# The second block of each expert, one weight piece behind the first instead of two

## The chip, the cores and the metric

The program runs on all 8 cores of one Trainium2 chip. A core has a matrix engine (TensorE, PE in the rows), a vector engine (DVE), a scalar engine (ACT), GpSimd (POOL) and SyncE (SP), and 16 DMA engines that move data between HBM and the on-chip buffer. The metric is the device time of the slowest core, in microseconds. The cores do not talk to each other: two of them share a sequence of 2048 tokens, and each computes the output of 1024.

## The reference

One transformer layer, attention and a mixture of experts side by side on the same normalised input:

```python
xn = _layernorm(x)                                   # x: (4, 2048, 2048)
# attention: 16 heads of 128, causal
q, k, v = split(xn @ W_qkv.T)
q, k = rms_norm(rope(q)), rms_norm(rope(k))
attn = softmax(where(causal, q @ k.T / sqrt(128), -1e9)) @ v
# experts: top 4 of 32 for each token
w, i = top_k(softmax(xn @ gate), 4); w = w / w.sum()
g, u = split(xn @ gate_up_proj[e])                   # 2048 -> 2 x 768
y[e] = (u * silu(g)) @ down_proj[e]                  # 768 -> 2048
out = x + attn @ W_o.T + sum_e(w_e * y[e])
```

The weights of the 32 experts are float32: 2048 x 1536 and 768 x 2048 values each. Every core reads all of them.

## The kernel before

**Pieces and blocks.** Each expert's weights are cut into 6 pieces of 128 x 6144 values (`NPC`, `PW`): pieces 0 to 3 are gate and up (a quarter of the columns each), 4 and 5 are down (half of the output columns each). A DMA from GpSimd loads a piece and converts it to bf16 in one of 5 buffers (`ring`, `NR = 5`); piece n of the 192 goes to buffer n % 5. A block is 128 tokens for one expert. Each expert e has two: m = 2e, which always uses the expert's own pieces, and x = 2e + 1, which holds either the expert's tokens beyond 128 or those of another, overfull expert. In the second case x needs other weights: after m has used a piece, `load_other` (L1287) issues an indirect DMA that writes the other expert's piece into the same buffer by the row numbers in `widx`; where x belongs to the same expert, all its row numbers lie beyond `bounds_check` and it copies nothing, but it is issued and raises its semaphore `rx_in` all the same.

**Steps.** An expert's work is a list of steps: TX (transpose the gathered tokens, `pe_tx`), GU i (`pe_gu`, L612, 16 matmuls on piece i), HT (transpose the hidden values, `pe_ht`), DN i (`pe_dn`, L634, 12 matmuls on piece 4 + i). `expert_steps` writes out their order over all experts; `schedule` puts one attention step behind each of them except TX (none behind the first 12 and the last 8, and none after some of the Q steps). Attention runs head by head: 8 steps with the projections of q and k (Q, QP, QS), 12 with scores and weighted sums (S), one SF; behind the later S steps of an odd head stand 8 steps of the v projection for the next two heads. All engines walk the same list `SCHED`, each doing its part.

**What each step waits for.** `pe_piece_in` (L604): block m waits for the load of its piece (`r_in`), block x for `load_other` of its piece (`rx_in`). GpSimd's part of a GU or DN step (L1373 to L1385) waits until TensorE has finished it, then issues

```python
                if u % 2 == 0:
                    load_other(gpsimd, piece)
                elif piece + NR < NE * NPC:
                    load_piece(gpsimd, piece + NR)
```

so the load of piece n + 5 is issued when x has used piece n. GpSimd also issues, on the same DMA queue, the gather of each block's tokens (`gather_x`), the scatter of each half of its output (`scatter_y`, which must land before `yb` of that half is written again by the next block, L764 and L1158) and the loads of the attention's weights (`load_w`). After the last expert step come 32 steps of the output projection W (L579) and the sums over each token's four expert outputs, read back by SyncE (L1416).

In the text, m0 to m5 and x0 to x5 are the steps of the two blocks on pieces 0 to 5 of an expert, L(n) is the load of piece n, and O(n) the `load_other` of piece n.

Of the kernel before, what the change touches and what calls it, by code (L numbers as in the profile page):

```python
# [26 lines left out]
NB = 2 * NE  # L27
# [52 lines left out]
def piece_step(b, i):  # L80
    return ("GU", b, i) if i < 4 else ("DN", b, i - 4)


def expert_steps():

    out = [("TX", 0, 0)]
    for e in range(NE):
        m, x = 2 * e, 2 * e + 1
        out.append(piece_step(m, 0))
        if e > 0:  # L90
            out += [("HT", m - 1, 0), piece_step(m - 1, 4)]
        out.append(piece_step(m, 1))
        if e > 0:
            out.append(piece_step(m - 1, 5))
        out += [("TX", x, 0), piece_step(m, 2), piece_step(x, 0), piece_step(m, 3), piece_step(x, 1),
                ("HT", m, 0), piece_step(m, 4), piece_step(x, 2)]
        if e + 1 < NE:
            out.append(("TX", m + 2, 0))
        out += [piece_step(m, 5), piece_step(x, 3)]
    return out + [("HT", NB - 1, 0), piece_step(NB - 1, 4), piece_step(NB - 1, 5)]  # L100


LATE_LN = 13
# [14 lines left out]
def schedule():  # L118


    att, exp, wo = attention_steps(), expert_steps(), output_steps()
    every = [i for i, st in enumerate(exp) if st[0] != "TX"]
    slots = every[HOLD:-SPARE]
    out, pos, rest = list(att[:LEAD]), LEAD, False
    for i, st in enumerate(exp):
        out.append(st)
        if st in LN_BEHIND:
            out.append(("LN", LN_BEHIND[st], 0))
        if i in slots and not rest and pos < len(att):
            out.append(att[pos])  # L130
            rest = rests_after(att[pos])
            pos += 1
        elif i in slots:
            rest = False
    assert pos == len(att)
    return out + wo
# [1407 lines left out]
```

How the kernel before makes its waits and increments, by code:

```python
    def m_read(engine, *key):  # L419
        bank, n = MU[key]
        engine.wait_ge(m_free[bank], n + 1)
# [1 line left out]
    def a_filled(engine, *key):  # L423
        engine.wait_ge(a_full[AU[key][0]], AF_COUNT[key])
# [1 line left out]
    def a_read(engine, *key):  # L426
        bank, n = AU[key]
        engine.wait_ge(a_free[bank], n + 1)
# [1 line left out]
    def v_filled(engine, p, tt):  # L430
        if p == 0:
            a_filled(engine, "V", p, tt)
        else:
            bank, n = MU["V", p, tt]
            engine.wait_ge(m_full[bank], n + 1)
# [1 line left out]
    def v_all_read(engine, p):  # L437
        for bank in range(4):
            uses = [n for b, n in (MU["V", p, tt] for tt in range(NTS // 2)) if b == bank]
            if uses:
                engine.wait_ge(m_free[bank], max(uses) + 1)
# [5 lines left out]
    def pe_ln(tensor, i):  # L447
        tensor.wait_ge(ln_out, i + 1)
        for half in range(2):
            bank, n = MU["LN", i, half]
            if n:
                tensor.wait_ge(m_free[bank], n)
            for k in range(8):
                tr = tensor.transpose(out=PMb[bank][:, k * P:(k + 1) * P],
                                      in_=xn_tmp[tmp_of(i)][:, (8 * half + k) * P:(8 * half + k + 1) * P],
                                      identity=identb[:])
            tr.then_inc(m_full[bank], 1)
# [8 lines left out]
    def pe_logits(tensor, tb):  # L466
        if tb == 0:
            tensor.wait_ge(gate_in, 16)
        pe_x_ready(tensor, tb)
        if tb >= 4:
            tensor.wait_ge(rt_top, tb - 3)
# [433 lines left out]
    def route_top4(vector):  # L905
        vector.wait_ge(rt_in, 32)
        vector.drain()
```

## Time and profile before

| | |
|---|---|
| median of 3 runs (lowest, highest) | 2446.39 us (2444.17, 2446.92) |
| the profiled execution | 2446.01 us |
| its span, slowest core (core 0) | 2444.4 us |
| spans of the 8 cores | 2409.4 to 2444.4 us |
| PE busy | 2094.5 us (86%) |
| DVE, ACT, POOL busy | 940.9, 977.7, 548.0 us |
| moved by DMA | 466.64 MB, 191 GB/s on average |
| TensorE clock granted, mean of core 0 | 0.947 |

The profiled execution took 2446.01 us, of which the span from the first to the last instruction is 2444.4 us. Core 0, the slowest, is the one shown. Until about 105 us the core normalises and routes; the expert steps with attention between them run from 105.5 us to 2260 us; the last 184 us are the output projection, the sums and the stores. The page's DMA row gives, in 40 slices of 61 us, how busy the 16 DMA engines were, in tenths; the windows give the same as a share. A share can be a little above 1, since packets of a DMA engine overlap. In a timeline row the bracket at the end says how long the engine was idle before the instruction and what ended it.

### The profile page before, as it was taken

The page shows a single profiled execution, that of the slowest core. Times are in us where ns is not written, and L with a number is a line of the kernel's source. Part 1 is how long each engine was busy: PE and PEld are TensorE (multiplying, and loading weights), DVE is VectorE, ACT ScalarE, POOL GpSimd, SP SyncE. Part 2 cuts the span into 40 slices and gives each one's busy share as a digit, 9 for nine tenths or more (in the row PEclk, how much of TensorE's full clock was granted, in tenths as well). Part 3 has the DMA queues.
Part 4 walks back from the last instruction along what each step waited for, and adds up shares of the span by engine and source line. Part 5 has one row for each costly group of instructions (what it writes and reads, how often), then busy time and mean ns, then how long its engine had stood idle before and what let it go on. Part 6 is the DMA issues. An engine that isn't in the chain of part 4 may idle for free.

```text
span 2444.4 us, 39783 instructions; the slowest of 8 cores (2409.4 to 2444.4 us)
## 1 busy us (share of the span) xinstructions
PE 2094.5 (86%) x12717; PEld 1204.2 (49%) x12905; DVE 940.9 (38%) x2004; ACT 977.7 (40%) x1949; POOL 548.0 (22%) x645
## 2 busy tenths in 40 slices
PE   3679799988898899888997899898998998888790
PEld 3445446644564457444654466445644574444340
DVE  7614342333324332434243423342243424342187
ACT  6614444353434443444344444444353434442000
POOL 0112222222222222222222122222222222222100
PEclk9889999999999999999999999999999999998895
DMA  8899999999999999999999999999999999999999
GB/s 281 196 187 176 181 172 179 172 178 175 181 180 182 180 170 178 176 183 181 168 178 179 180 182 174 183 179 178 180 184 176 179 179 182 182 181 235 250 294 309
DMA packets 107928, 466.64 MB, mean 191 GB/s; under 512 B 49744, under 2 KB 52432, under 8 KB 78160
## 3 DMA queue, kind: packets, MB, share of 16 engines
q0 software_dynamic: 92304, 386.20, 89.6%
q1 hardware_dynamic: 10256, 63.97, 8.1%
q10 hardware_dynamic: 5168, 13.92, 1.5%
q8 instruction: 113, 1.85, 0.3%
q14 instruction: 87, 0.71, 0.1%
HBM read 1371.56 MB, written 82.31 MB: 595 GB/s over the span
## 4 chain that ended last, share of the span: by engine, by line
PE 60%; DMA 24%; DVE 5%; issue 4%; ACT 3%; DVEq 2%; ACTq 1%; POOL 0%; SPq 0%; POOLq 0%
PE PM L620 21%; DMA ring<-wall 18%; PE PA L540 12%; PE PM L642 11%; PE PM L508 8%; DMA y4b<-y_scr 3%; DMA wend<-watt 2%; PE PM L599 1%; PE PA L560 1%; DVE resid L1176 1%; PE PA L575 1%; PE PA L558 1%; DMA ring<-wall,widx 1%; ACT sl L756 1%; PE PA L516 1%
## 5 line engine op out<-in xcount | busy, mean ns | idle before, releaser
L620 PE MATMUL PM<-ring,xT 128*128 128x384 bf16 x4096 | 729.2, 333 | 61.2 <-DMA ring<-wall 50.3
L620 PEld LDWEIGHTS PM<-ring,xT 128*128 128x128 bf16 x4096 | 403.6, 100 | 345.3 <-issue 93.4
L642 PE MATMUL PM<-ring,hT 128*128 128x512 bf16 x1465 | 384.7, 414 | 56.0 <-DVE hT L1265 22.0
L1289 POOL DMA_INDIRECT ring<-wall,widx x192 | 196.2, 1022 | 750.9 <-PE PM L620 365.2
L540 PE MATMUL PA<-xnT,wring 128*128 128x512 bf16 x1495 | 342.7, 379 | 2.2 <-issue 0.2
L754 ACT ACTIVATE sl<-gs 128x192 f32<-128x192 f32 x256 | 92.9, 363 | 592.7 <-DVE gs L1142 568.2
L642 PEld LDWEIGHTS PM<-ring,hT 128*128 128x128 bf16 x1536 | 156.6, 104 | 251.9 <-issue 117.7
L1149 DVE TENSOR_TENSOR gs<-gs,sl 128x192 f32<-128x192 f32 x256 | 91.6, 358 | 419.4 <-ACT sl L758 380.2
L1142 DVE TENSOR_SCALAR gs<-PM 128x192 f32<-128x192 f32 x256 | 91.2, 356 | 414.5 <-PE PM L620 402.4
L1283 POOL DMA_DIRECT2D ring<-wall x190 | 107.1, 564 | 631.3 <-PE PM L642 293.8
L540 PEld LDWEIGHTS PA<-xnT,wring 128*128 128x128 bf16 x1536 | 150.2, 98 | 178.4 <-issue 0.6
L736 ACT ACTIVATE attnT<-PA 128x512 bf16<-128x512 f32 (+3 forms) x384 | 165.7, 482 | 132.2 <-PE PA L575 131.7
L508 PE MATMUL PM<-wring,xnT 128*128 128x256 bf16 x1792 | 204.8, 273 | 0.0
L1159 DVE COPY yb<-PM 128x512 f32<-128x512 f32 x128 | 88.3, 690 | 286.8 <-PE PM L642 280.6
L508 PEld LDWEIGHTS PM<-wring,xnT 128*128 128x128 bf16 x1792 | 174.8, 98 | 25.1 <-issue 0.3
L1306 POOL DMA_INDIRECT y_scr<-yb,tabS x128 | 138.8, 1084 | 71.9 <-issue 48.3
L558 PE MATMUL PA<-attnT,vbuf 128*128 128x512 bf16 (+3 forms) x357 | 111.0, 324 | 42.0 <-DVE attnT L1127 23.9
L756 ACT ACTIVATE sl<-sl,fconst_sb 128x192 f32<-128x192 f32 x256 | 116.3, 454 | 17.8
L560 PE MATMUL PA<-attnT,onesb2d 128*128 128x512 bf16 (+3 forms) x384 | 121.3, 329 | 1.9 <-DVE attnT L1127 0.5
L765 ACT COPY yb<-PM 128x512 f32<-128x512 f32 x128 | 75.1, 586 | 115.0 <-PE PM L642 111.1
L1094 DVE TENSOR_TENSOR qa<-q_sb,rope_sb 128x512 f32<-128x512 bf16 x96 | 66.4, 692 | 122.3 <-ACT q_sb L725 119.9
L575 PE MATMUL PA<-qf,kf 128*128 128x512 bf16 (+3 forms) x373 | 93.7, 331 | 17.2 <-DVE kf L1110 9.1
(148 smaller groups left out, 1986.8 us busy)
## 6 DMA issues: line engine op xcount, KB each, us to landing
ring<-wall POOLq DMA_DIRECT2D x190, 1536.0 KB
y4b<-y_scr SPq DMA_DIRECT2D x15, 2048.0 KB, 19.3
wring<-watt POOLq DMA_DIRECT2D x56, 512.0 KB
xstage<-x_tiles SPq DMA_DIRECT2D x16, 1024.0 KB, 19.4
resid<-x_tiles SPq DMA_DIRECT2D x1, 8192.0 KB, 49.9
out<-resid ACTq DMA_DIRECT2D x15, 512.0 KB, 20.1
xn_scr<-xn_tmp ACTq DMA_DIRECT2D x8, 512.0 KB, 27.5
wend<-watt POOLq DMA_DIRECT2D x8, 512.0 KB, 38.0
```

The lines of the kernel that those rows point to most:

```text
L508: mm = tensor.matmul(out=held[bank][:, s * 256:(s + 1) * 256], lhsT=xcols(k, (2 * tt + s) * P, P), rhs=wring[(w0 + k // 8) % NW][:, (k % 8 ...
L540: mm = tensor.matmul(out=PA[bank][:], lhsT=wring[w % NW][:, k * HD:(k + 1) * HD], rhs=xcols(k, tg * 512, 512), start=(k == 0), stop=(k == ...
L558: tensor.matmul(out=PA[ab][:, c0:512], lhsT=vbuf[:, kt * 256 + (h % 2) * P: kt * 256 + (h % 2 + 1) * P], rhs=attnT[t % 4][:, c0:512], star ...
L560: tensor.matmul(out=PA[db][:, c0:512], lhsT=onesb2d[:], rhs=attnT[t % 4][:, c0:512], start=first, stop=last, skip_group_check=True).then_i ...
L575: tensor.matmul(out=PA[bank][:, c0:512], lhsT=kf[:, kt * P:(kt + 1) * P], rhs=qf[:, g * 512 + c0:(g + 1) * 512], start=True, stop=True, sk ...
L620: mm = tensor.matmul(out=PM[bank][:, 0:384], lhsT=xT[b % 2][:, k * P:(k + 1) * P], rhs=buf[:, k * 384:(k + 1) * 384], start=(k == 0), stop ...
L642: mm = tensor.matmul(out=PM[bank][:], lhsT=hT[:, j * P:(j + 1) * P], rhs=buf[:, j * 1024 + c * 512: j * 1024 + (c + 1) * 512], start=(j == ...
L736: scalar.activation(out=attnT[t % 4][:, c0:512], in_=PA[bank][:, c0:512], func=AF.Exp).then_inc(a_free[bank], 1)
L756: scalar.activation(out=s[:], in_=s[:], func=AF.Ln, bias=fconst[:, 4:5])
L1283: gpsimd.dma_start(out=ring[n % NR][:], in_=wall_d[n * P:(n + 1) * P, :].rearrange("(b a) f -> a b f", a=16)).then_inc(r_in[n % NR], 16)
L1289: gpsimd.indirect_dma_start(out=ring[n % NR][:], out_offset=None, in_=wall_d[:], in_offset=bass.IndirectOffsetOnAxis(ap=widx[:, i * 33 + e ...
L1306: gpsimd.indirect_dma_start(out=y4_d[i][:], out_offset=bass.IndirectOffsetOnAxis(ap=tabS[:, NB + b:NB + b + 1], axis=0), in_=yb[i][:], in_ ...
```

## The change

Between the two blocks of an expert the order of the steps changes. Before, x works two pieces behind m: m2 x0 m3 x1 m4 x2 m5 x3, and x4 and x5 come behind m0 and m1 of the next expert. After, it works one piece behind: m1 x0 m2 x1 m3 x2 m4 x3 m5 x4, and x5 comes behind m0 of the next expert. From m's step on a piece to x's step on it are now three steps instead of five. Nothing else is changed; the number of steps, instructions and DMAs stays the same. The changed kernel is 3 lines shorter, so that L620 of before is L617 of after.

```diff
@@ -88,16 +88,13 @@
         m, x = 2 * e, 2 * e + 1
         out.append(piece_step(m, 0))
         if e > 0:
-            out += [("HT", m - 1, 0), piece_step(m - 1, 4)]
-        out.append(piece_step(m, 1))
-        if e > 0:
             out.append(piece_step(m - 1, 5))
-        out += [("TX", x, 0), piece_step(m, 2), piece_step(x, 0), piece_step(m, 3), piece_step(x, 1),
-                ("HT", m, 0), piece_step(m, 4), piece_step(x, 2)]
+        out += [("TX", x, 0), piece_step(m, 1), piece_step(x, 0), piece_step(m, 2), piece_step(x, 1),
+                piece_step(m, 3), piece_step(x, 2), ("HT", m, 0), piece_step(m, 4)]
         if e + 1 < NE:
             out.append(("TX", m + 2, 0))
-        out += [piece_step(m, 5), piece_step(x, 3)]
-    return out + [("HT", NB - 1, 0), piece_step(NB - 1, 4), piece_step(NB - 1, 5)]
+        out += [piece_step(x, 3), piece_step(m, 5), ("HT", x, 0), piece_step(x, 4)]
+    return out + [piece_step(NB - 1, 5)]
```

First place: GpSimd's queue of DMAs, in a stretch early in the expert stage. `ring_45` to `ring_49` are the five buffers; `ring<-wall` is the load of a new piece, issued when x is done with the old one in that buffer, and `ring<-wall,widx` is `load_other`, issued when m is done with the piece. Before:

```order
L1289 DMA ring_46<-wall,widx 128x6144
L1283 DMA ring_49<-wall 128x1x6144
L1289 DMA ring_47<-wall,widx 128x6144
L1283 DMA ring_45<-wall 128x1x6144
L1289 DMA ring_48<-wall,widx 128x6144
L1306 DMA y_scr<-yb_74,tabS 4096x1024
L1283 DMA ring_46<-wall 128x1x6144
```

After:

```order
L1286 DMA ring_45<-wall,widx 128x6144
L1280 DMA ring_49<-wall 128x1x6144
L1286 DMA ring_46<-wall,widx 128x6144
L1280 DMA ring_45<-wall 128x1x6144
L1286 DMA ring_47<-wall,widx 128x6144
L1280 DMA ring_46<-wall 128x1x6144
L1286 DMA ring_48<-wall,widx 128x6144
```

Between `load_other` of buffer 46 and the row that tells of x's step on it (`ring_46<-wall`) stood two other loads; now there is one. And `load_other` of buffer 46 stood ahead of the load into buffer 49, and now stands right behind it.

Second place: TensorE at the end of the last expert (L630 is HT, `hb_77` of block m and `hb_78` of block x; L620 is GU, L642 DN; `ring_46` holds the last piece of all). Before:

```order
L630 MATMUL PM<-identb,hb_77 128x128 x6
L642 MATMUL PM<-ring_45,hT 128x512 x12
L620 MATMUL PM<-ring_48,xT_73 128x384 x16
L642 MATMUL PM<-ring_46,hT 128x512 x12
L620 MATMUL PM<-ring_49,xT_73 128x384 x16
L630 MATMUL PM<-identb,hb_78 128x128 x6
L642 MATMUL PM<-ring_45,hT 128x512 x12
L642 MATMUL PM<-ring_46,hT 128x512 x12
```

After:

```order
L617 MATMUL PM<-ring_48,xT_73 128x384 x16
L627 MATMUL PM<-identb,hb_77 128x128 x6
L639 MATMUL PM<-ring_45,hT 128x512 x12
L617 MATMUL PM<-ring_49,xT_73 128x384 x16
L639 MATMUL PM<-ring_46,hT 128x512 x12
L627 MATMUL PM<-identb,hb_78 128x128 x6
L639 MATMUL PM<-ring_45,hT 128x512 x12
L639 MATMUL PM<-ring_46,hT 128x512 x12
```

x's step on piece 2 (`ring_48,xT_73`) stood behind DN 4 of m and now stands ahead of HT of m; x's step on piece 3 (`ring_49,xT_73`) stood behind m's step on the last piece and now stands ahead of it. The last piece itself (`ring_46,hT`, its first row) is the fourth step in the one list and the fifth in the other.

Third place: GpSimd's DMAs around the load of the last piece, `L1278 DMA ring_46` before and `L1275 DMA ring_46` after (the last two loads go by an indirect DMA as well; `ring_48` holds piece 2 of the last expert). Before:

```order
L1289 DMA ring_47<-wall,widx 128x6144
L1278 DMA ring_45<-wall,widx 128x6144
L1306 DMA y_scr<-yb_75,tabS 4096x1024
L1289 DMA ring_48<-wall,widx 128x6144
L1278 DMA ring_46<-wall,widx 128x6144
L1289 DMA ring_49<-wall,widx 128x6144
```

After:

```order
L1286 DMA ring_47<-wall,widx 128x6144
L1275 DMA ring_46<-wall,widx 128x6144
L1286 DMA ring_48<-wall,widx 128x6144
L1286 DMA ring_49<-wall,widx 128x6144
L1286 DMA ring_45<-wall,widx 128x6144
```

`load_other` of piece 2 (`ring_48`) was issued ahead of the last load and is now issued behind it.

## Rows read from the trace of the kernel before

**Rows 1.** The page of before: span, busy engines, DMA busy by slice, queue q0.

```profile
span 2444.4 us, 39783 instructions; the slowest of 8 cores (2409.4 to 2444.4 us)
PE 2094.5 (86%) x12717; PEld 1204.2 (49%) x12905; DVE 940.9 (38%) x2004; ACT 977.7 (40%) x1949; POOL 548.0 (22%) x645
...
DMA  8899999999999999999999999999999999999999
...
q0 software_dynamic: 92304, 386.20, 89.6%
```

**Rows 2.** Busy time in windows, one attention stage each.

```profile
core 0: us, PE busy (x) PEld busy (x) DVE busy (x) ACT busy (x) POOL busy (x), PEclk, DMA share, GB/s
363.00:460.00 97.00, 92.37 (x652) 61.74 (x661) 24.37 (x65) 36.34 (x78) 25.71 (x30) 0.98 0.97 175
515.00:568.00 53.00, 44.78 (x273) 25.06 (x279) 17.07 (x49) 25.81 (x58) 13.65 (x16) 0.97 1.02 178
568.00:624.00 56.00, 49.19 (x262) 25.34 (x265) 25.79 (x48) 23.91 (x45) 13.96 (x16) 0.97 0.95 179
828.00:880.00 52.00, 49.06 (x275) 25.64 (x279) 25.91 (x47) 24.68 (x45) 15.78 (x18) 1.00 0.96 171
1138.00:1241.00 103.00, 95.05 (x657) 62.77 (x664) 24.10 (x67) 37.04 (x80) 24.07 (x28) 0.95 0.96 172
1404.00:1495.00 91.00, 89.64 (x654) 61.21 (x660) 25.01 (x68) 37.62 (x83) 24.12 (x28) 1.00 1.01 178
```

**Rows 3.** TensorE's waits: waiting line, releaser, us in total, times, longest.

```profile
PE PM L620 <- DMA ring<-wall: 50.3, 21, 5.7
...
PE PM L642 <- DMA ring<-wall: 20.9, 8, 6.1
```

**Rows 4.** Timeline of GpSimd, 1292 to 1350 us: start, us, line, idle before.

```profile
1306.90 0.57 POOL L1283 DMA_DIRECT2D ring<-wall  x1 [0.59 <-PE PM L620]
...
1315.96 0.57 POOL L1283 DMA_DIRECT2D ring<-wall  x1 [1.50 <-PE PM L620]
1322.72 1.04 POOL L1289 DMA_INDIRECT ring<-wall,widx  x1 [6.18 <-PE PM L620]
1329.15 0.56 POOL L1283 DMA_DIRECT2D ring<-wall  x1 [5.39 <-PE PM L642]
```

**Rows 5.** Timeline of TensorE, 1309 to 1332 us.

```profile
1319.18 2.76 PE L620 MATMUL PM<-ring,xT 128*128 128x384 bf16 x16 [2.62 <-DMA ring<-wall]
```

**Rows 6.** Timeline of GpSimd, 84 to 170 us.

```profile
116.01 1.19 POOL L1295 DMA_DIRECT2D wring<-watt  x2
...
124.42 1.02 POOL L1289 DMA_INDIRECT ring<-wall,widx  x1 [3.39 <-PE PM L620]
127.71 0.57 POOL L1283 DMA_DIRECT2D ring<-wall  x1 [2.27 <-PE PM L620]
```

**Rows 7.** Timeline of TensorE, 105 to 160 us.

```profile
139.92 4.35 PE L642 MATMUL PM<-ring,hT 128*128 128x512 bf16 x11 [6.10 <-DMA ring<-wall]
...
147.67 4.09 PE L620 MATMUL PM<-ring,xT 128*128 128x384 bf16 x16 [3.40 <-DMA ring<-wall,widx]
```

**Rows 8.** Chain that ended last, 2150 to 2300 us: start, us, what.

```profile
2220.03 21.66 DMA ring<-wall,widx
```

**Rows 9.** Timeline of TensorE, 2170 to 2300 us, the last expert's end.

```profile
2241.93 4.44 PE L642 MATMUL PM<-ring,hT 128*128 128x512 bf16 x12 [3.16 <-DMA ring<-wall,widx]
2246.20 2.77 PE L620 MATMUL PM<-ring,xT 128*128 128x384 bf16 x16
2252.09 0.49 PE L630 MATMUL PM<-identb,hb 128*128 128x128 bf16 x6 [3.12 <-DVE hb L1151]
2253.89 6.39 PE L642 MATMUL PM<-ring,hT 128*128 128x512 bf16 x23 [1.30 <-DVE hT L1265]
```

**Rows 10.** Timeline of all engines, 2240 to 2262 us.

```profile
2248.47 1.01 POOL L1306 DMA_INDIRECT y_scr<-yb,tabS  x1 [0.30 <-issue]
...
2260.84 0.59 ACT L765 COPY yb<-PM 128x512 f32<-128x512 f32 x1 [3.89 <-DMA y_scr<-yb,tabS]
```

## The prediction

> **What bounds the kernel now.** I read the page first, then the busy time by attention stage, TensorE's waits, and last the timelines of the two engines that hand the ring buffers to each other, GpSimd and TensorE. The reader is to see in the page that TensorE is busy for 86% of the span while the DMA engines are busy for 90% or more of every slice from the third to the last, with most of that time in GpSimd's queue q0 [rows 1]. In the expert stage both are near full: the windows show TensorE busy 84 to 99% and DMA shares of 0.95 to 1.02 [rows 2]. TensorE's waits for a piece are few, 50.3 + 20.9 = 71.2 us in 29 waits [rows 3]. So the stream of loads sets the pace, and TensorE is only a little faster. The pace is (2220.03 - 127.71) / 186 = 11.25 us a piece: the row at 127.71 is the load of piece 5 [rows 6], the one at 2220.03 that of piece 191 [rows 8].
>
> The two are not balanced in each stage. In the S steps of an even head (515 to 568 us) TensorE is busy for 44.8 of 53 us, at a DMA share of 1.02: it waits for pieces there. In the S and V steps of an odd head it is busy for 92.4 of 97, 95.1 of 103 and 89.6 of 91 us, and in Q steps for 49.1 of 52: there it hardly keeps up, and the DMA share falls to 0.97, 0.96, 0.96 and 0.95 in four of the five stretches shown [rows 2]. What carries the stream over a slow stage is the lead, the work already queued on the DMA engines when TensorE gives the next buffer free. It is won in the S steps of the even heads and used up in the roughly 200 us of Q, S with V, and Q that follow; with 16 heads this happens 8 times.
>
> **The change part by part.** Instructions and DMAs are the same in number and size, so their own cost changes by 0. What changes is who waits for whom, in three places.
>
> *The lead.* Its largest size is read where TensorE waits for a piece. At 1319.18 m starts a step whose load has just landed [rows 5]. The loads issued at 1306.90 and 1315.96 stand in the queue, and the next is issued at 1329.15, when x is done [rows 4], 9.97 us after m's start. Two pieces take 2 x 11.25 = 22.5 us, so the queue could have gone without that issue for 22.5 - 10.0 = 12.5 us more.
>
> After the change the first thing held up is x, not m. O(n) copies nothing, but it stands in q0 behind the loads issued before it, and now L(n+3) is issued right ahead of it (first place in the order). The trace has one such wait: x2 of the first expert starts at 147.67, released by its `load_other` [rows 7], which was issued at 124.42 [rows 6]. That is about 23 us for a DMA without data. Of what was in the queue ahead of it, piece 4 was there at 139.92 [rows 7], and two loads of attention weights (116.01) followed it [rows 6]. So it landed in its turn. By the Trainium skill, "DMA: Bandwidth & Descriptors", section "Queues, rings and completion order", data descriptors carry no barrier and completion is not FIFO per issuing engine, so one could expect an empty DMA to be told at once, and the sum would lose its lead term; the same section says that the semaphore's increment lands only after every earlier write of that DMA engine, and the row at 147.67 agrees with this second half.
>
> So in the new order x on piece n starts when L(n+3) has landed. At that moment one load, L(n+4), is queued, and L(n+5) is issued once x is done: 3.54 us after a GU step's start, as from 1319.18 to GpSimd's next row at 1322.72 [rows 4, 5]. The largest lead is then 11.25 - 3.5 = 7.7 us, 4.8 us less than now. That the ring buffer comes free a piece earlier does not show in it, since x cannot run ahead of the queue. Each of the 8 cycles can lose up to 4.8 us of stream, 38 us in all, where the lead is fully used up; where some is left over it loses less. The DMA share says where it is used up: in the 4 stretches with 0.95 to 0.97 (they lie in four different cycles) the queue already ran thin, so I charge them in full, 4 x 4.8 = 19 us. The other four I charge at a quarter, 5 us: a choice, since a share such as the 1.01 of 1404 to 1495 us does not tell how much was left. Sum 24 us; bounds 0 and 38.
>
> *Waits and the clock.* x will wait often but shortly. Where TensorE had been idle for 2.62 us the 16 matmuls took 2.76 us [rows 5]; after 3.40 us idle they took 4.09 us [rows 7], so a long wait costs 1.3 us more. Such waits lie where TensorE is ahead anyway, and I take 0 for them; if one in each cycle reached a slow stage, 8 x 1.3 = 11 us, which I keep for the upper end.
>
> *The output buffers.* m4 and x4 write the same `yb` and now lie three steps apart instead of five, as do m5 and x5. A scatter issued at 2248.47 let the next copy go at 2260.84, 12.4 us later [rows 10]. Three steps with attention between are about 1.5 x 11.25 = 17 us, so this is covered, and it is dear only if cover is gone: behind ACT's copy wait the exponentials of attention. I take 0 here, up to 10 us for the range.
>
> *The end.* No attention steps stand in the last 8 places, and the last load lands at 2220.03 + 21.66 = 2241.69 [rows 8]. Before, m5, x3, HT, x4, x5 follow it, from 2241.93 to 2253.89 + 6.39 = 2260.28, 18.35 us [rows 9]. After, `load_other` of piece 2 is issued behind the last load (third place), so x2 waits for that landing too, and behind it come HT, m4, x3, m5, HT, x4, x5. With the prices of rows 9 this is x2 at the slow first-step price 4.44, HT and its copy 0.49 + 1.30, three steps at 2.77 (8.3), 0.35 of what is left of the 3.12 wait once m5 covers the rest, then 0.49 + 1.30 + 6.39: 23.1 us, 4.7 more. There is a second path: x5's copy waits for the scatter of m5. It was 2241.93 + 4.44, then 2.1 us to the scatter's issue and 12.4 to the copy, 2260.84 [rows 9, 10]; m5 now ends 14.5 us after the landing instead of 4.4, so this path grows by 10 us. The loads of the output projection's weights are queued behind the last scatter, so the shift reaches the end. Between 4.7 and 10 I take 8, nearer to the second, because that path already ends last now.
>
> *A gain.* In a slow stage the earlier issue could refill the queue. What is there to win is the dips: 0.03 x 97 + 0.05 x 56 + 0.04 x 52 + 0.04 x 103 = 12 us [rows 2]. I take 0, because a lead cut to 7.7 us works against it, and keep -12 as the lower bound.
>
> Sum: 0 + 24 + 0 + 0 + 8 + 0 = +32 us on the profiled execution's own 2446.0 us (span 2444.4, 1.6 around it), which is 0.4 us under the median shown. Forecast: 2478 us.
>
> **The rivals.**
>
> *Faster: the empty DMA does not hold x back.* If `rx_in` rises on its own, L(n+5) is issued one piece earlier relative to m, the dips close and the end does not grow: 2446 - 12 = 2434 us. For it: in most of the stage no row shows such a wait at all. Against it: before, m waits for a later load than O(n) is queued behind, so it could hardly show, and where it could, it did [rows 7].
>
> *No change: the lead is never used up.* The dips could be short moments between transfers, not an empty queue. Then the shorter lead costs nothing, and the end costs at most what is not made up by loads that run faster late: 2446 to 2451 us, say 2449. For it: TensorE is idle for 4.6 of 97 us even in a slow stage [rows 2]. Against it: the shares in the four stretches lie under those of all other windows shown.
>
> *Much slower: the margin is spent more than once a cycle.* A cycle has two Q stages and one S stage with V; if each of these 24 stretches starts from a lead already at its cap and uses it up, the loss is 24 x 4.8 = 115 us; if two in three do, 77 us: 2446 + 77 + 8 = 2531 us. It decides from the point where TensorE's share in those stretches, 0.88 to 0.99 now [rows 2], leaves it no chance to win the lead back. Against it: in three of the five shown the share is below 0.95, so TensorE wins some of it back inside the stretch.
>
> **How the numbers follow.** Likeliest case 0.68, own range 2460 (end 4.7, two cycles in full 10) to 2505 (lead 38, clock 11, end 10). Faster rival 0.11, no change 0.12, much slower 0.09. The range goes from 2438, which leaves most of the faster rival out, to 2510: about 2 in 10 are outside. This kernel's measurement can tell about 0.2%, 5 us, from no change. Faster by more than that 0.11, within it 0.12, slower 0.77.
>
> **What would show it.** In the profile after: TensorE's waits of L617 and L639 on `DMA ring<-wall,widx` rise from one or two to dozens and take over from those on `ring<-wall`; the DMA share falls below 0.97 in Q stages and in S stages with V; TensorE's share in the S steps of even heads rises little, since it waits there as before; from the last landing to the last L639 it takes 22 to 29 us instead of 18.6. The forecast is wrong if x's steps start without a wait while loads issued before their `load_other` are still under way; if the DMA shares of the slow stages stay at 0.95 to 1.0 although the waits moved, the lead term is too large; and if the pace of 11.25 us a piece is kept and the span is still longer, only the end was right.

## The result, and the profile after

| | before | after |
|---|---|---|
| median of 4 runs (lowest, highest) | 2446.59 us (2444.17, 2446.92) | 2516.60 us (2507.65, 2638.95) |
| the profiled execution | 2446.01 us | 2516.63 us |
| its span, slowest core | 2444.4 us (core 0) | 2515.1 us (core 6) |
| TensorE clock granted, that core | 0.947 | 0.945 |

The ratio is 1.0274, 95% interval 1.0247 to 1.0301: slower by 70 us, where +32 was forecast. All ratios here leave out executions in which the cores of one die were disturbed, as the one of 2638.95 us was. The page of the changed kernel, to be held against [rows 1]:

```profile
span 2515.1 us, 39790 instructions; the slowest of 8 cores (2480.8 to 2515.1 us)
PE 2102.1 (84%) x12725; PEld 1203.4 (48%) x12905; DVE 942.5 (37%) x2004; ACT 977.8 (39%) x1949; POOL 547.5 (22%) x645
...
DMA  8899999999999999998999999999999999999999
...
q0 software_dynamic: 92304, 386.20, 86.1%
```

The same work was done in more time: TensorE is busy 7.6 us longer, the packets and bytes of q0 are equal, and its share fell from 89.6% to 86.1%. The DMA row is still nearly all nines and hides the loss. TensorE's waits name it (waiting line, releaser, us in total, times, longest):

```profile
PE PM L617 <- DMA ring<-wall,widx: 151.2, 48, 16.2
...
PE PM L639 <- DMA ring<-wall,widx: 25.1, 13, 4.6
```

176.3 us in 61 waits, all on `load_other`, against 71.2 us in 29 waits on the loads themselves [rows 3]. The same attention stages as in [rows 2], from the first matmul of each on core 6:

```profile
core 6: us, PE busy (x) PEld busy (x) DVE busy (x) ACT busy (x) POOL busy (x), PEclk, DMA share, GB/s
379.00:478.00 99.00, 92.80 (x642) 60.35 (x651) 23.46 (x62) 36.05 (x77) 25.10 (x29) 0.98 0.93 172
531.00:589.00 58.00, 46.76 (x276) 25.89 (x281) 16.27 (x47) 23.96 (x54) 13.14 (x16) 0.94 1.02 178
589.00:641.00 52.00, 48.01 (x259) 24.45 (x261) 25.63 (x48) 24.83 (x46) 13.83 (x17) 1.00 1.01 182
853.00:906.00 53.00, 50.22 (x270) 25.44 (x273) 26.54 (x47) 25.91 (x46) 15.02 (x16) 0.97 0.99 176
1176.00:1278.00 102.00, 91.44 (x641) 60.89 (x646) 24.33 (x69) 37.83 (x85) 21.52 (x26) 0.98 0.99 174
1441.00:1545.00 104.00, 95.44 (x666) 63.32 (x671) 25.50 (x70) 38.79 (x86) 24.65 (x29) 0.97 0.97 176
```

The forecast wanted the DMA share of the slow stages below 0.97 and a small rise of TensorE's share in the S steps of an even head. Single windows of two different cores do not settle it: of the five slow ones three rose, and only the first fell below 0.97. In the S steps of the even head TensorE's share fell, from 0.84 to 0.81. All stages together show it more clearly. Worked out from the packets and the first matmul of each stage in both traces, as a mean over the 8 cores:

| stages | time before, after | DMA share before, after | DMA idle time before, after |
|---|---|---|---|
| 7 with S and V (odd heads 1 to 13) | 678.1, 702.5 us | 1.00, 0.96 | 11.2, 44.2 us |
| 16 with Q | 848.9, 867.6 us | 1.01, 0.98 | 11.3, 37.7 us |
| 8 with S of an even head | 443.7, 458.2 us | 1.02, 0.99 | 2.8, 15.2 us |

DMA idle time counts how many packets were under way at each moment: 16 is full, and what is missing to 16 is added up as a share of the time. So the stages with V did fall below 0.97, the Q stages fell less than forecast, and the even-head stages, which were to win the lead, ran thin as well. The timeline of GpSimd between 815 and 850 us shows a place of it:

```profile
819.60 0.56 POOL L1280 DMA_DIRECT2D ring<-wall  x1 [4.36 <-PE PM L639]
820.89 1.02 POOL L1303 DMA_INDIRECT y_scr<-yb,tabS  x1 [0.73 <-issue]
822.21 1.04 POOL L1295 DMA_INDIRECT xg<-xn_scr,tabS  x1 [0.30 <-issue]
824.63 1.00 POOL L1286 DMA_INDIRECT ring<-wall,widx  x1 [1.39 <-PE PM L617]
831.74 0.57 POOL L1280 DMA_DIRECT2D ring<-wall  x1 [6.10 <-PE PM L617]
...
845.26 0.57 POOL L1280 DMA_DIRECT2D ring<-wall  x1 [8.32 <-PE PM L617]
```

and the chain that ended last, the same stretch (start, us, what):

```profile
824.63 15.39 DMA ring<-wall,widx
...
840.27 4.43 PE PM L617 x16
```

The `load_other` issued at 824.63 copies nothing and lands 15.39 us later, behind the load of 819.60 and also behind a scatter of `yb` and a gather of `xg` that stand between them. x's matmuls follow at 840.27, at the slow price of 4.43 us, and only then is the next buffer free: load follows load by 845.26 - 831.74 = 13.5 us, 2.3 more than the old pace.

Where the time lies, worked out from the landings and issues in both traces, as a mean over the 8 cores:

| stretch | before | after | difference |
|---|---|---|---|
| start to the issue of L(8) | 160.4 | 171.4 | +11.0 |
| L(8) to the issue of L(191), 183 pieces | 2044.9 | 2100.3 | +55.4 |
| to the end of the last DN | 38.9 | 48.8 | +9.9 |
| to the end | 185.4 | 177.8 | -7.6 |

Together +68.7 us. The DMA idle time between 100 and 2200 us was 32 us before and is 106 us after: 74 us of new idle time, about the size of the loss. How much was left in the queue when a load was issued (landing of the load ahead minus issue) was 14.3 us at the 95th percentile, 8.8 in the median and 2.5 at the 5th; after it is 7.9, 3.9 and -1.7, negative when that load had already landed. This is the lead at each issue. Of 187 loads, 22 were issued when the one ahead had landed, before one, and under 2 us were left at 47, before at 6 (means per core).

### The profile page after: what moved, and what is told of

The parts are those of the page before. It is cut to its first block, busy times and chain, and to the rows that moved or that the text cites. A ratio compares the mean times of both kernels' runs of the same rounds, so it can differ in the third digit from the quotient of the medians.

```text
span 2515.1 us, 39790 instructions; the slowest of 8 cores (2480.8 to 2515.1 us)
## 1 busy us (share of the span) xinstructions
PE 2102.1 (84%) x12725; PEld 1203.4 (48%) x12905; DVE 942.5 (37%) x2004; ACT 977.8 (39%) x1949; POOL 547.5 (22%) x645
## 2 busy tenths in 40 slices
DMA packets 107928, 466.64 MB, mean 186 GB/s; under 512 B 49744, under 2 KB 52432, under 8 KB 78160
## 3 DMA queue, kind: packets, MB, share of 16 engines
q0 software_dynamic: 92304, 386.20, 86.1%
## 4 chain that ended last, share of the span: by engine, by line
PE 56%; DMA 29%; DVE 5%; issue 5%; ACT 3%; DVEq 2%; POOL 0%; ACTq 0%; SPq 0%; POOLq 0%
DMA ring<-wall,widx 24%; PE PM L617 19%; PE PM L639 12%; PE PA L537 9%; PE PM L505 7%; DMA y4b<-y_scr 3%; PE PM L596 2%; PE PA L557 2%; DVE resid L1173 1%; DMA wend<-watt 1%; PE PA L572 1%; PE PA L555 1%; DMA xstage<-x_tiles 1%; ACT sl L753 1%; DMA xg<-xn_scr,tabS 1%
## 5 line engine op out<-in xcount | busy, mean ns | idle before, releaser
L617 PE MATMUL PM<-ring,xT 128*128 128x384 bf16 x4096 | 752.6, 340 | 155.6 <-DMA ring<-wall,widx 151.2
L617 PEld LDWEIGHTS PM<-ring,xT 128*128 128x128 bf16 x4096 | 407.6, 101 | 452.7 <-issue 219.8
L639 PE MATMUL PM<-ring,hT 128*128 128x512 bf16 x1488 | 368.4, 398 | 52.8 <-DMA ring<-wall,widx 25.1
L639 PEld LDWEIGHTS PM<-ring,hT 128*128 128x128 bf16 x1536 | 152.9, 102 | 242.8 <-issue 91.5
L555 PE MATMUL PA<-attnT,vbuf 128*128 128x512 bf16 (+3 forms) x340 | 105.2, 323 | 29.8 <-DVE attnT L1124 18.6
```

The lines of the kernel that those rows point to most:

```text
L555: tensor.matmul(out=PA[ab][:, c0:512], lhsT=vbuf[:, kt * 256 + (h % 2) * P: kt * 256 + (h % 2 + 1) * P], rhs=attnT[t % 4][:, c0:512], star ...
L617: mm = tensor.matmul(out=PM[bank][:, 0:384], lhsT=xT[b % 2][:, k * P:(k + 1) * P], rhs=buf[:, k * 384:(k + 1) * 384], start=(k == 0), stop ...
L639: mm = tensor.matmul(out=PM[bank][:], lhsT=hT[:, j * P:(j + 1) * P], rhs=buf[:, j * 1024 + c * 512: j * 1024 + (c + 1) * 512], start=(j == ...
```

## The experiments

Chips differ: the kernel before took 2478.9, 2464.2, 2466.0, 2447.1 and 2468.3 us on those of the five batches below, so runs are compared by their ratio to it, and the absolute numbers of an expectation only by their distance from it.

### Without load_other

`after_no_other` is the changed kernel and `before_no_other` the kernel before, with the DMA left out (so blocks of another expert compute with the wrong weights) and x waiting for the load itself:

```diff
-        if b % 2:
-            tensor.wait_ge(rx_in[n % NR], 16 * (n // NR + 1))
-        else:
-            tensor.wait_ge(r_in[n % NR], 16 * (n // NR + 1))
+        tensor.wait_ge(r_in[n % NR], 16 * (n // NR + 1))
...
-                    load_other(gpsimd, piece)
```

> The changed order without any load_other: GpSimd does not issue it, and x waits for its piece's own load (r_in), as m does. Left out are the weights of other experts for overfull blocks. Queue theory (x waits for an empty DMA that stands behind the newest load, so the lead is capped at 7.7 us): the whole loss of 70 us goes, 2425 to 2450 us. Rival (the loss is from the shorter distance itself: output buffers yb written again after three steps, DN steps close together): the time stays at 2490 to 2520 us.

> The old order without any load_other, x waiting for r_in; the same part is left out as in the kernel above. It prices the empty DMAs themselves (192 issues of 1 us on GpSimd and their packets). Queue theory: in the old order they are always there in time, so 2435 to 2450 us. Rival (the empty DMAs are dear as such, by their packets on the DMA engines): under 2430 us.

Measured: 0.9962 [0.9951, 0.9973] and 0.9977 [0.9955, 0.9999]. Both are as the queue theory expected. All of the 2.7% is gone, and the new order of steps is as good as the old. So the order costs nothing by itself; the `load_other` in it does. The page of `after_no_other` has

```profile
DMA packets 80279, 466.52 MB, mean 189 GB/s; under 512 B 22096, under 2 KB 24784, under 8 KB 50512
```

where both full kernels have 107928 packets and 466.64 MB: `load_other` is 27,649 packets with 0.12 MB, 144 for each of the 192 and 4 bytes in a packet, so none of them copied weights here. In the old order, where hardly anyone waits for it, it is worth 0.2% of the time (0.0 to 0.5 by the interval). In the changed order another wait then comes up (waits of `after_no_other`, core 0):

```profile
ACT yb L759 <- DMA y_scr<-yb,tabS: 287.6, 48, 17.0
...
PE PM L614 <- ACT yb L759: 43.4, 15, 6.5
...
PE PM L636 <- DMA ring<-wall: 15.2, 2, 7.7
```

With a longer lead the `yb` scatters land late enough for ACT's copy to wait 48 times. This is the cost that I had put at 0; in the changed kernel itself it stands for 16.7 us in 2 waits of ACT.

### The old steps with the new place in the queue

`before_late_other` keeps the old steps and issues O(n) directly behind L(n+3):

```diff
-                    load_other(gpsimd, piece)
...
-                elif piece + NR < NE * NPC:
-                    load_piece(gpsimd, piece + NR)
+                else:
+                    if piece + NR < NE * NPC:
+                        load_piece(gpsimd, piece + NR)
+                    if piece + 2 < NE * NPC:
+                        load_other(gpsimd, piece + 2)
```

> The old order of steps, but load_other of piece n is issued not at m's step on it, but behind the load of piece n + 3, at x's step on piece n - 2. The steps, their distance of five and the output buffers stay as in the old order; only the lead at a wait becomes that of the new one (x waits for L(n+3)). Queue theory: 35 to 60 us slower than before, 2480 to 2505 us. Rival (distance of steps, yb): no change, 2440 to 2452 us.

Measured: 1.0118 [1.0093, 1.0142], +29 us: slower as the theory of the lead said, but below its band of 35 to 60 us and under half of the changed kernel's loss. TensorE's waits (core 5) and GpSimd's timeline:

```profile
PE PM L620 <- DMA ring<-wall,widx: 78.4, 42, 5.2
PE PM L642 <- DMA ring<-wall,widx: 44.8, 17, 5.1
```

```profile
1299.94 0.55 POOL L1283 DMA_DIRECT2D ring<-wall  x1 [11.43 <-PE PM L642]
1300.76 1.04 POOL L1289 DMA_INDIRECT ring<-wall,widx  x1 [0.27 <-issue]
1302.07 1.25 POOL L1306 DMA_INDIRECT y_scr<-yb,tabS  x1 [0.27 <-issue]
```

Nearly as many waits (59) as after (61), but none above 5.2 us. The scatter stands behind `load_other` here, not ahead of it. O(n) lands 0.2 us after L(n+3) (0.2 to 0.4 from the 5th to the 95th percentile), and the DMA idle time is 61 us where `before_no_other` on the same chip has 28.

`before_other_next` keeps the old steps too, but issues O(n) where the changed kernel does, when m is done with piece n + 1:

```diff
-                    load_other(gpsimd, piece)
...
+                    if piece > 0:
+                        load_other(gpsimd, piece - 1)
```

> The old order of steps, but load_other of piece n is issued at m's next step, on piece n + 1. GpSimd's queue is then row for row that of the changed kernel for long stretches, scatters and gathers between a load and the empty DMA behind it included, while TensorE's steps and their distances are the old ones. Queue theory in full (the order in the queue is the whole cause, and what made the changed kernel lose more than the late load_other is what stands between load and empty DMA): 1.024 to 1.030 of before. Rival (the queue makes 1.2%, the rest comes from the order of TensorE's steps, with HT, m4 and TX between x2 and x3): 1.010 to 1.018.

Measured: 1.0262 [1.0236, 1.0289], beside 1.0277 for the changed kernel. TensorE's old order with the new queue gives the whole loss. Its waits (core 0):

```profile
PE PM L620 <- DMA ring<-wall,widx: 122.3, 42, 13.7
...
PE PM L642 <- DMA ring<-wall,widx: 28.6, 14, 3.9
```

`before_late_other` differs from this kernel in that `load_other` is issued one step earlier, so that nothing lies between a load and the next `load_other`. What lies there in this kernel are scatters, gathers and attention weights, each up to 0.5 MB, an estimated 2.9 us at the 178 GB/s of the windows. There are 148 of them, in 104 places, and 115, in 78 of 189 places, in the changed kernel (counted in the traces). So the old steps come to the same loss with more such transfers than the new ones, and this run does not by itself tell what the new steps cost.

### The changed steps with the old place in the queue

`after_load_behind` holds L(n+5) back until the next `load_other` is issued, so that O(n+2) stands ahead of it:

```diff
                     load_other(gpsimd, piece)
+                    if held is not None:
+                        load_piece(gpsimd, held)
+                        held = None
...
-                    load_piece(gpsimd, piece + NR)
+                    held = piece + NR
```

> The new order of steps, but the load that x's step on piece n sets free is issued only after the next load_other, at m's step on piece n + 2. Each load_other then has one load less ahead of it, though every load is issued one step later than it could be. Queue theory: x waits for L(n+2) with two loads behind it, a lead of 13 us again, so 2440 to 2465 us. Rival (distance of steps): 2500 us or more, and the later issues add to it.

Too few executions are left for a ratio. Two, of 2504.99 and 2505.90 us, lie about 1.1% above the 2478.9 us of before, so the expectation of a time near it missed. The waits of core 1 say why this is no clean reversal:

```profile
ACT yb L762 <- DMA y_scr<-yb,tabS: 275.2, 54, 12.1
...
PE PM L617 <- DMA ring<-wall,widx: 55.9, 22, 10.4
PE PM L617 <- ACT yb L762: 54.6, 17, 6.6
```

TensorE's waits for `load_other` fell from 61 to 23 (22 of L617, one of L639), and TensorE waits for the output buffer instead, 54.6 us. Since the edit also delays the load, it shows that the place in the queue matters, and not how much.

### The other end: load_other last

`before_last_other` puts O(n) behind L(n+4), so that at x's start nothing can be queued:

```diff
-                    load_other(gpsimd, piece)
...
-                elif piece + NR < NE * NPC:
-                    load_piece(gpsimd, piece + NR)
...
+                else:
+                    if piece + NR < NE * NPC:
+                        load_piece(gpsimd, piece + NR)
+                    if piece + 1 < NE * NPC:
+                        load_other(gpsimd, piece + 1)
```

> The old order with load_other of piece n issued as late as it can be, behind the load of piece n + 4, at x's step on piece n - 1. Then nothing is queued behind what x waits for, and the lead is below zero: each load starts only after x's step, its issue and its start, about 3.5 + 2 us. Queue theory: over 10% slower than before, 2750 to 3100 us, a period of 13 to 15 us a piece. Rival (where the empty DMA stands matters little once the distance in steps is five): under 2550 us.

Measured in a single execution: 3488.16 us, 1.42 times before: the direction and the mechanism as expected, the price above the expected band. The granted clock was low, 0.85 on core 0 and 0.79 on core 7; their spans differ by 1.1% only, 3448.9 and 3486.5 us, so the lower of the two clocks is not what makes it long, but what the clock adds on all cores was not separated.

```profile
span 3486.5 us, 39971 instructions; the slowest of 8 cores (3448.9 to 3486.5 us)
...
DMA  9766656755565556555665556555575656555599
```

```profile
PE PM L620 <- DMA ring<-wall,widx: 520.3, 111, 15.9
```

```profile
1515.24 0.58 POOL L1283 DMA_DIRECT2D ring<-wall  x1 [13.28 <-PE PM L642]
...
1532.84 0.56 POOL L1283 DMA_DIRECT2D ring<-wall  x1 [13.14 <-PE PM L620]
```

The page's DMA row falls to 5 to 7 tenths, and this piece takes 1532.84 - 1515.24 = 17.6 us (16.6 in the mean over the stage and the cores): with no lead each piece pays its load, its latency and x's step one after the other. The mean packet of a load takes 1031 ns here and 1177 ns in the kernel before (both worked out from the traces), so the packets were faster on the emptier queue, but by far not enough. From no lead at all (1.42) over the changed kernel (1.027) and one load's lead (1.012) to none of this dependency (0.998) the time falls in one order.

### The changed kernel again, and its start

`after_again` is the changed kernel without an edit, on the chip of this batch; `after_start_old` gives the first expert the old steps:

```diff
+        if e == 0:
+            out += [piece_step(0, 0), piece_step(0, 1), ("TX", 1, 0), piece_step(0, 2), piece_step(1, 0),
+                    piece_step(0, 3), piece_step(1, 1), ("HT", 0, 0), piece_step(0, 4), piece_step(1, 2),
+                    ("TX", 2, 0), piece_step(0, 5), piece_step(1, 3), ("HT", 1, 0), piece_step(1, 4)]
+            continue
```

> The changed kernel as it is, run again beside the experiments below, so that all have the same chip and the same runs of before. All theories: 1.024 to 1.030 of before, as measured at first.

> The new order from the second expert on, the first expert in the old order up to x3. In the changed kernel the load of piece 8 is issued 11 us later than before, since x1 and x2 of the first expert wait 9.7 and 16.2 us for empty DMAs behind the first loads. Theory that this is lost for good: 8 to 12 us faster than the changed kernel. Rival (the DMA engines are full there anyway, and the stream makes it up): within 4 us of it.

Measured: 1.0277 [1.0251, 1.0303] and 1.0256 [1.0221, 1.0291]. In the changed kernel x's first steps wait longer than any later one; TensorE's timeline, 128 to 165 us, and GpSimd's:

```profile
133.59 7.09 PE L617 MATMUL PM<-ring,xT 128*128 128x384 bf16 x32 [9.73 <-DMA ring<-wall,widx]
...
156.91 4.77 PE L617 MATMUL PM<-ring,xT 128*128 128x384 bf16 x16 [16.23 <-DMA ring<-wall,widx]
```

```profile
138.65 0.56 POOL L1280 DMA_DIRECT2D ring<-wall  x1 [13.86 <-PE PM L617]
...
162.23 0.56 POOL L1280 DMA_DIRECT2D ring<-wall  x1 [19.75 <-PE PM L617]
```

The old start issues L(8) 8.7 us earlier (162.1 against 170.8), but at L(191) only 3.5 us of it are left (mean over the cores). The ratios differ by 0.2%, within their intervals, so most of what the start loses is caught up or lost anyway: nearer to the rival than to the 8 to 12 us.

### The spacing of the steps

In the changed list HT, m4 and TX stand between x2 and x3, while the other x steps are one GU or DN step apart. `after_tx_late` puts TX behind x3, `after_tx_early` between m3 and x2:

```diff
+        out.append(piece_step(x, 3))
         if e + 1 < NE:
             out.append(("TX", m + 2, 0))
-        out += [piece_step(x, 3), piece_step(m, 5), ("HT", x, 0), piece_step(x, 4)]
+        out += [piece_step(m, 5), ("HT", x, 0), piece_step(x, 4)]
```

```diff
-                piece_step(m, 3), piece_step(x, 2), ("HT", m, 0), piece_step(m, 4)]
+                piece_step(m, 3)]
         if e + 1 < NE:
             out.append(("TX", m + 2, 0))
-        out += [piece_step(x, 3), piece_step(m, 5), ("HT", x, 0), piece_step(x, 4)]
+        out += [piece_step(x, 2), ("HT", m, 0), piece_step(m, 4),
+                piece_step(x, 3), piece_step(m, 5), ("HT", x, 0), piece_step(x, 4)]
```

> The new order with one step moved: the transposes of the next block's tokens (TX) stand behind x3 instead of between m4 and x3. In the changed kernel the load that x3 sets free is issued on average 0.4 us before the one ahead of it has landed, those of x0, x1 and x2 about 4.7 us before. Spacing theory (between x2 and x3 stand HT, m4 and TX, so one interval in six is too long for the short lead): 8 to 20 us faster than the changed kernel, and x3's load issued 1 us earlier or more. Rival (only the cap of the lead counts, one step's place doesn't): within 5 us of the changed kernel.

> The new order with the transposes of the next block (TX) moved ahead, between m3 and x2, so that HT and m4 alone stand between x2 and x3 and the intervals between x's steps are as even as in the old order. Spacing theory: 0.6 to 1.5% faster than the changed kernel, 1.013 to 1.022 of before, x3's load issued 2 us earlier. Rival (queue alone): 1.024 to 1.030, as the changed kernel.

The first has too few executions for a ratio; two, of 2526.8 and 2533.1 us, are some 2.7% above before, 2 to 9 us below the 2535.4 us of `after_again`. The second: 1.031 [1.0219, 1.0401], too wide to tell. The spacing itself moved as meant. When the load that x3 sets free is issued, the lead is 0.5 us in `after_again`, where the other five have 2.4 to 5.5; it is 1.6 us in `after_tx_late` and 1.5 in `after_tx_early` (means, from the landings). Alone, neither move shows a gain in time that is clear of the noise.

### The small transfers

`after_small_behind` issues x's scatters and x's token gather behind the next `load_other` instead of at their step:

```diff
+                    if u % 2:
+                        small.append(("G", u))
...
-                if kind == "DN":
+                if kind == "DN" and u % 2 and u < NB - 1:
+                    small.append(("S", u, v))
+                elif kind == "DN":
```

`after_small_tx` is that edit and the one of `after_tx_early` together.

> The new order of TensorE's steps, but the scatters of block x's output and the gather that TX of x starts are issued behind the next load_other, not ahead of it. In the changed kernel a scatter, gather or attention load stands between a load and the next load_other in 78 of 189 places; here in 20, all attention loads. Queue theory (these transfers lengthen what x waits for and so take from the lead): about what the late load_other cost, 1.010 to 1.018 of before. Rival (the new order of the steps itself costs the difference, whatever the queue): 1.024 to 1.030.

> The changed order with both edits that alone gave little: block x's scatters and TX x's gather behind the next load_other, and the next block's TX between m3 and x2. What is left of the difference to the old order with the late load_other (1.012) would then be neither what stands in the queue nor the uneven distance between x's steps. Theory that the two act together (with a lead under one piece either one alone is enough to empty the queue): 1.010 to 1.018 of before. Rival (something else in the new order costs about 1%): 1.020 to 1.027.

Measured: 1.0231 [1.0202, 1.0261], between the two bands that were expected, and 1.0148 [1.0125, 1.0171], as expected. The places with a transfer ahead of `load_other` fell from 78 to 20. The second comes close to `before_late_other`, and its DMA idle time is 67 us after 106; the first alone leaves it at 104, though in a profiled execution of 2523.12 us, 19 us longer than its other three. Its waits (core 6) are still many, since x still waits for L(n+3):

```profile
PE PM L618 <- DMA ring<-wall,widx: 124.4, 51, 18.7
PE PM L640 <- DMA ring<-wall,widx: 40.9, 15, 5.2
```

So most of the loss beyond `before_late_other` lies in the two together, small transfers ahead of `load_other` and steps unevenly spaced. How it divides between them is open: the transfers alone gave 0.4%, with intervals that still overlap, the spacing nothing measurable, both 1.3%. None of these kernels does the whole work faster than before; its order stays the best one. A branch that skips an empty `load_other` was not tried.

## Why the prediction was right in direction and short by half

*What bounds the kernel, and who waits.* Right. The stream of loads sets the pace, x waits for `load_other` dozens of times, and both kernels without it run at the speed of before.

*The empty DMA lands in its turn.* Right. In the kernel before, O(n) landed 8.0 to 13.2 us ahead of L(n+3) (5th to 95th percentile). In the changed kernel it lands 0.3 us behind it in the median, 1.4 us at the 75th and 3.6 at the 95th percentile; in `before_late_other`, where no other transfer can stand between, 0.2 to 0.4 us up to the 95th. By the Trainium skill, "DMA: Bandwidth & Descriptors", section "Queues, rings and completion order", a semaphore's increment lands only after every earlier write of its DMA engine. These landings agree.

*The lead.* This is the step that failed: a lead cut by 4.8 us costs at most 4.8 us in "each of the 8 cycles", and the term came to 24 us. It measured 55.4 us from L(8) to L(191). That the lead shrinks was right, and by about as much as forecast: at the issue of a load it fell by 4.9 us in the median and 6.4 at the 95th percentile. The counting was not. By the table of stages, 71.8 us of new DMA idle time lie in 31 stages: 4.7 us in each stage with S and V, as much as I had charged for a whole cycle, 1.7 in each Q stage, of which a cycle has two, and 1.6 in each even-head S stage, where I let the lead be won back at no loss. A cycle thus loses 9.6 us and not 4.8. The sign that I had named for this, slow stages at 0.95 to 1.0 as proof of a term too large, pointed the wrong way: their shares were 0.96 and 0.98 and the term was too small.

The size of the cap was also off, and its make-up. L(n+5) was issued at the earliest 3.5 us after O(n)'s landing, as worked out. But 11.25 us is the pace with all small transfers in it. Where x had waited (L(n+5) issued within 4.5 us of the landing) and L(n+4) alone stood behind O(n), that load landed 9.3 us after O(n), and the lead at the issue was 5.5 us in the median, not 7.7; with one small transfer behind O(n) besides it was 7.3. One or two small transfers ahead of O(n) and none behind it left 5.5 and 4.9: x waits for them too, which I had left out, and they add nothing to the lead, as they would behind O(n). `before_late_other` has them all behind and its stretch from L(8) to L(191) is 27.8 us longer than that of `before_no_other`, near my 24. I read the other half of the 55 as what small transfers ahead and uneven steps take, by the runs above; no single run isolates it.

*The start.* It had no term and took 11 us to L(8). Most of that is made up later: the 8.7 us that the old start wins there are 3.5 us at L(191).

*Waits and the clock.* Taken as 0, up to 11. TensorE's busy time rose by 7.6 us, at a mean granted clock of 0.945 after 0.947. How much of that reached the time cannot be told apart.

*The output buffers.* Taken as 0, and right for this kernel, with a reason that I had not given: a scatter lands 12.0 us after its issue in the median, where it took 15.5 before. In `after_no_other`, with a longer lead, it takes 18.5 us, and the wait is there. In `after_load_behind` it takes 13.1 us and ACT waits all the same; why is open.

*The end.* +8 forecast, +9.9 to the end of the last DN; on core 6 the last load is issued at 2289.58 and lands at 2301.95 (from the trace's landings), and TensorE ends thus:

```profile
2302.88 2.76 PE L617 MATMUL PM<-ring,xT 128*128 128x384 bf16 x16 [3.25 <-DMA ring<-wall,widx]
...
2309.61 4.90 PE L639 MATMUL PM<-ring,hT 128*128 128x512 bf16 x11 [3.63 <-DVE hT L1262]
...
2325.59 1.87 PE L639 MATMUL PM<-ring,hT 128*128 128x512 bf16 x4 [4.59 <-DMA ring<-wall,widx]
...
2332.81 5.28 PE L639 MATMUL PM<-ring,hT 128*128 128x512 bf16 x12 [3.05 <-DMA ring<-wall,widx]
```

From the landing to 2338.09 it takes 36.1 us, not the 23.1 worked out nor the 22 to 29 given as the sign: x4 and x5 wait for their own `load_other`, issued behind m4 and m5 and landing 10.0 and 11.6 us later, which I had not counted, and m4 follows a 3.63 us wait for its copy at 4.90 us. The first of these two `load_other`, issued at 2315.28, had nothing of GpSimd's ahead of it, since the DMA before it had landed at 2302.84; what was under way was the load of the residual stream, 8 MB that SyncE had issued at 2303.96. Against that the last load took 12.4 us instead of 21.66 [rows 8], with 1.8 us left in the queue ahead of it instead of 9.6. Two misses of opposite sign gave nearly the forecast sum, which is luck. And the step "the shift reaches the end" was wrong. The chain of after and, below it, that of before show that the load of the output projection's weights made most of it up:

```profile
2342.33 33.06 DMA wend<-watt
```

```profile
2264.91 40.77 DMA wend<-watt
```

It took 33.06 us against 40.77, and the end as a whole cost 9.9 - 7.6, about 2 us, by the means over the cores.

*The rivals.* "Faster" and "no change" fell with the first traces. "Much slower", to which I gave 0.09, had the size (2531 us) and the right idea, a margin spent more than once a cycle. It tied the loss to the 24 slow stretches, and 59 of the 72 us of new DMA idle time do lie in such stages; but those with V lose almost three times as much as a Q stage, and the rest lies in the even-head stages. The sum of the measured terms is 11 + 55 + 10 - 8 = 68 us, where mine was 32.

## What to carry to other kernels

A DMA that moves nothing is still a place in a queue: whoever waits for it waits for all that was issued ahead, so moving a consumer earlier past one load can cost more than any engine time. When a change shortens the lead of a saturated stream, compare the new lead with the time of one piece and with the unevenness of the steps that refill it; here, below one piece, small transfers and uneven steps together cost as much as the slow stages were expected to. And look at how much is left in the queue at each issue, since a row of nines hid 74 us.

## What the runs showed of the hardware

- An indirect DMA with all rows out of bounds, queued right behind a 3.1 MB (fp32) load, raised its semaphore 0.2 us after that load's (`before_late_other`). From its own issue it took 10.4 us in the median of the changed kernel and 15.3 us in the kernel before. One with nothing of its own queue ahead took 10.0 us beside an 8 MB load of SyncE.
- After a load was issued when the one ahead had landed, its first packet came 1.3 to 3.6 us later, 2.0 in the median of the changed kernel (5th to 95th percentile, worked out from the packet records).
- The same 16 matmuls took 2.76 us after an idle time of 2.62 us [rows 5], and, in the changed kernel, after 3.16 us as well, but 4.43 us after 4.13 us (both on L617):

```profile
828.30 2.76 PE L617 MATMUL PM<-ring,xT 128*128 128x384 bf16 x16 [3.16 <-DMA ring<-wall,widx]
...
840.27 4.43 PE L617 MATMUL PM<-ring,xT 128*128 128x384 bf16 x16 [4.13 <-DMA ring<-wall,widx]
```

- One unchanged kernel took 2446.6 us on one chip and 2478.9 us on another, 1.3% apart, about half of the effect studied: times of different chips can only be compared by their ratio to a kernel that ran on both.
